# Four edge columns per product in the edge counts of a graph-attention stage

**Trace summary.** One profiled execution on the slowest core, in us unless ns is written; L12 is line 12 of the kernel. 1 busy time (PEld: TensorE's weight loads), 2 busy tenths in 40 slices (PEclk: granted clock), 3 DMA queues, 4 the chain that ended last, 5 costly groups with the idle time before them and its releaser, 6 DMA issues.

```text
span 1331.6 us, 16493 instructions
## 1 busy us (share of the span) xinstructions
PE 1049.6 (79%) x5062; PEld 642.2 (48%) x5062; DVE 775.1 (58%) x1501; ACT 440.4 (33%) x912; POOL 558.7 (42%) x578
## 2 busy tenths in 40 slices
PE   4749987878879778888997692968787686877996
PEld 3634433333333333334443682846565465655785
DVE  5545686676586776864887920334445344445568
ACT  3224453544444545542222320312121121211251
POOL 6325655565655656560000036254544545441011
PEclk9979888988989899989999576977888787787998
DMA  9425665566564556662101010001000010010002
GB/s 242 139 71 179 189 188 164 174 206 195 181 192 157 188 185 201 197 185 80 32 0 2 18 12 5 2 5 35 4 4 3 4 35 4 4 4 1 1 4 73
DMA packets 121521, 118.68 MB, mean 89 GB/s; under 512 B 41706, under 2 KB 108918, under 8 KB 121462
## 3 DMA queue, kind: packets, MB, share of 16 engines
q1 hardware_dynamic: 98678, 72.42, 18.4%
q0 software_dynamic: 22784, 45.57, 12.6%
HBM read 112.47 MB, written 5.46 MB: 89 GB/s over the span
## 4 chain that ended last, share of the span: by engine, by line
PE 45%; DVE 19%; another core or an unknown queue 15%; issue 13%; ACT 3%; DVEq 2%; POOL 1%; DMA 1%; SPq 0%; ACTq 0%
PE psum L951 8%; PE psum L940 7%; PE psum L822 7%; PE psum L809 5%; PE psum L920 4%; DVE psum L1378 3%; DVE x_rows L1809 2%; DVE high L1382 2%; PE psum L928 2%; DVE high L1386 2%; PE psum L855 2%; PE psum L862 2%; PE psum L832 1%; DVE high L1687 1%
## 5 line engine op out<-in xcount | busy, mean ns | idle before, releaser
L620 POOL DMA_INDIRECT high<-xn_rows,srci x336 | 319.0, 949 | 240.5 <-issue 101.1
L822 PE MATMUL psum<-high 128*64 128x512 f32 x672 | 214.1, 694 | 1.3 <-DVE high L1386 1.3
L951 PE MATMUL psum<-high 128*125 128x256 f32 x640 | 167.8, 412 | 36.7 <-issue 17.7
L809 PE MATMUL psum<-filter_weights,shared 54*128 54x256 f32 x672 | 120.9, 442 | 93.1 <-DVE high L1386 82.4
L652 POOL DMA_INDIRECT high<-source_rows,high x104 | 100.7, 968 | 190.0 <-DVE high L1651 162.0
L1678 DVE TENSOR_SCALAR parts<-iota,high 128x500 fp32r<-128x500 f32 x104 | 49.9, 480 | 215.6 <-remote 181.2
L951 PEld LDWEIGHTS psum<-high 128*125 128x125 f32 x640 | 129.7, 205 | 70.3 <-issue 31.1
L809 PEld LDWEIGHTS psum<-filter_weights,shared 54*128 54x128 f32 x672 | 71.8, 203 | 180.9 <-DVE high L1386 118.3
L940 PE MATMUL psum<-xT,high 128*128 (+1 forms) x640 | 145.9, 385 | 10.0 <-issue 8.3
L1105 ACT ACTIVATE high<-high 128x1024 f32<-128x1024 f32 x96 | 91.2, 950 | 182.9 <-DVE high L1382 111.1
L1378 DVE TENSOR_TENSOR psum<-psum,high 128x1024 f32<-128x1024 f32 x96 | 104.8, 1092 | 70.8 <-remote 43.1
(11 more groups left out here) (271 smaller groups left out, 1241.3 us busy)
## 6 DMA issues: line engine op xcount, KB each, us to landing
high<-in_ea SPq DMA_DIRECT2D x48, 896.0 KB
shared<-in_ea SPq DMA_DIRECT2D x96, 108.0 KB
high<-xn_rows,srci POOLq DMA_INDIRECT x336
high<-in_w SPq DMA_DIRECT2D x8, 512.0 KB
x_rows<-in_x SPq DMA_DIRECT2D x5, 448.0 KB
xn_rows<-low SPq DMA_DIRECT2D x5, 448.0 KB
out_rows<-x_rows SPq DMA_DIRECT2D x5, 448.0 KB
high<-source_rows,high POOLq DMA_INDIRECT x104
```

What stands on the lines that cost most here:

```text
L620: pool.indirect_dma_start(gath[j % DEPTH][:, t, :], None, xn_rows_d, bass.IndirectOffsetOnAxis(ap=srci[:, j, t:t + 1], axis=0)).then_inc(s ...
L809: ins = pe.matmul(bank[2 + s // 2][:, C * (s % 2):C * (s % 2) + C], feat[j % 2][r:r + 54, slot, :], wf[r:r + 54, :], start=True, stop=True)
L822: ins = pe.matmul(bank[j % 2][g, :], sel[j % 2][:, t, :], msgs[j % DEPTH][:, t, :], start=(t < 2), stop=(t >= CT - 2), skip_group_check=True)
L951: ins = pe.matmul(bank[4 + h][0:NB, C * b:C * b + C], hid[h][:, k, NB * b:NB * b + NB], W2s[e % 2][:, k, :], start=(k == 0), stop=(k == HM ...
```

**Timings so far.**

| What | Value |
|---|---|
| median of the runs | 1334.97 us (1322.37 to 1339.05) |
| the profiled execution | 1333.4 us, of which the span is 1331.6 us |
| PE busy | 1049.6 us (79%) |
| DVE busy | 775.1 us (58%) |
| POOL busy | 558.7 us (42%) |
| mean granted clock of PE | 0.873 |
| chain that ended last, by engine | PE 45%, DVE 19%, another core or an unknown queue 15%, issue 13% |

**Reference program.**

```python
h = (x_flat @ W_gat).reshape(M, HEADS, NUM_EXPERTS)          # M = 2500, 4 heads, 4 experts
e = leaky_relu(a_src[src] + a_dst[dst], 0.2)                 # per edge and head
ee = exp(e - segment_max(e, dst)[dst])
denom = segment_sum(ee, dst)
agg = segment_sum(h[src] * (ee / denom[dst])[:, :, None], dst) + b_gat
scores = layernorm(agg).reshape(M, HEADS, NUM_EXPERTS).mean(1)
... # top 2 of scores, softmax; out = sum of gate * (gelu(x @ W1 + b1) @ W2 + b2)
```

**Change tried.** The two digits of a destination get the bases 79 and 32 in place of 50 and 50: lower digit = destination modulo 32, upper digit = destination divided by 32 (0 to 78). Four edge columns stand side by side in the free dimension, so the one-hot of four lower digits has 32 x 4 = 128 columns and that of four upper digits 79 x 4 = 316. One matmul of 128 stationary and 316 moving columns multiplies all four with all four. The blocks in which the column numbers agree are the counts; the other twelve of the sixteen are not used. The 22 column quadruples of a round are split 6, 5, 6, 5 over its quarters. At the end the whole product, 128x316, is copied to SBUF, and four fp32 matmuls with columns of the identity pick and add the like blocks to 79x32. `digit_quads` takes the place of `digit_pairs`, in another tile's space, and is made by POOL later in the program.

```diff
-QT = 22
+QUADS = (6, 5, 6, 5)
-RB = 50
+LOWER = 32
+UPPER = -(-N // LOWER)
...
 # POOL: at the start, and after the second partition_all_reduce
-            pool.iota(digit_pairs[:, :, :], pattern=[[1, RB], [0, 2]], ...).then_inc(constants_made, 1)
+            pool.iota(digit_quads, pattern=[[1, UPPER], [0, 4]], ...).then_inc(digits_ready, 1)
...
 # PE
-            pe.matmul(bank[7][0:RB, 0:RB], zeros[:, 0:RB], zeros[:, 0:RB], start=True, stop=True,
+            pe.matmul(bank[7][:, 0:4 * UPPER], zeros[:, 0:P], zeros[:, 0:4 * UPPER], start=True, stop=True,
...
-                for t in range(QT):
-                    ins = pe.matmul(bank[7][0:RB, 0:RB], upper_hot[k % 2][:, t // 2, :, t % 2],
-                                    lower_hot[k % 2][:, t // 2, :, t % 2],
+                for t in range(QUADS[k]):
+                    ins = pe.matmul(bank[7][:, 0:4 * UPPER], lower_hot[k % 2][:, t].rearrange("p a s -> p (a s)"),
+                                    upper_hot[k % 2][:, t].rearrange("p a s -> p (a s)"),
                                     start=False, stop=True, skip_group_check=True)
...
             step(e, 0, False)
+            pe.wait_ge(counts_copied, 1)
+            by_column = pair_counts.rearrange("p (a s) -> p s a", s=4)
+            own_column = ident[:, :].rearrange("p (a s) -> p s a", s=4)
+            for s in range(4):
+                ins = pe.matmul(bank[7][0:UPPER, 0:LOWER], by_column[:, s], own_column[:, s], start=(s == 0), stop=(s == 3))
+            ins.then_inc(counts_added, 1)
...
             pe.wait_ge(value_sums_copied, 1)
+            pe.wait_ge(counts_taken, 1)
...
 # DVE
-                for buf, of in ((upper_hot[k % 2], cnt_upper), (lower_hot[k % 2], cnt_lower)):
-                    pairs = of[:, bass.ds(r * (4 * QT) + k * QT, QT)].rearrange("p (q s) -> p q s", s=2)
-                    ins = TT(buf, pairs.unsqueeze(2).broadcast_to((P, QT // 2, RB, 2)),
-                             digit_pairs[:, :, :].unsqueeze(1).broadcast_to((P, QT // 2, RB, 2)), ALU.is_equal)
+                q = QUADS[k]
+                for buf, of, d in ((upper_hot[k % 2], cnt_upper, UPPER), (lower_hot[k % 2], cnt_lower, LOWER)):
+                    quads = of[:, bass.ds(r * RCOLS + 4 * sum(QUADS[:k]), 4 * q)].rearrange("p (q s) -> p q s", s=4)
+                    ins = TT(buf[:, 0:q], quads.unsqueeze(2).broadcast_to((P, q, d, 4)),
+                             digit_quads[:, 0:d, :].unsqueeze(1).broadcast_to((P, q, d, 4)), ALU.is_equal)
...
+            dve.wait_ge(digits_ready, 1)
             logits(0, 0, 1)
...
-            dve.tensor_copy(pair_counts[0:RB, 0:RB], bank[7][0:RB, 0:RB]).then_inc(counts_copied, 1)
+            dve.tensor_copy(pair_counts, bank[7][:, 0:4 * UPPER]).then_inc(counts_copied, 1)
...
+            dve.wait_ge(counts_added, 1)
+            dve.tensor_copy(all_counts[0:UPPER, 0:LOWER], bank[7][0:UPPER, 0:LOWER]).then_inc(counts_taken, 1)
             dve.wait_ge(last_functions, 2)
             dve.wait_ge(counts_loaded, 16)
...
 # SP
-            sp.wait_ge(counts_copied, 1)
-            sp.dma_start(counts_d, pair_counts[0:RB, 0:RB]).then_inc(counts_stored, 16)
+            sp.wait_ge(counts_taken, 1)
+            sp.dma_start(counts_d, all_counts[0:UPPER, 0:LOWER]).then_inc(counts_stored, 16)
```

More of the change, by code:

```diff
@@ L78 @@
 KCAP = EC + 4 * G
-RB = 50
-CCOLS = 4 * QT * ROUNDS
+LOWER = 32
+UPPER = -(-N // LOWER)
+RCOLS = 4 * sum(QUADS)
+CCOLS = RCOLS * ROUNDS
 HID = 512
@@ L126, in build @@
         tails_d = nc.dram_tensor("tails", [2 * P, TAIL], F32).ap()
-        counts_d = nc.dram_tensor("counts", [RB, RB], F32).ap()
+        counts_d = nc.dram_tensor("counts", [UPPER, LOWER], F32).ap()
         segment_maxima_d = nc.dram_tensor("segment_maxima", [N, HEADS], F32).ap()
@@ L162, in build @@
         second_feature = sb("second_feature", [P, NW])
-        digit_pairs = sb("digit_pairs", [P, RB, 2], BF16)
+        digit_quads = second_feature[:, 0:2 * UPPER].bitcast(BF16).rearrange("p (a s) -> p a s", s=4)
+        pair_counts = second_feature[:, 2 * UPPER:6 * UPPER]
         cnt_upper = sb("cnt_upper", [P, CCOLS], BF16)
@@ L309, in build @@
         hid = [cut(high, o + i * HM * HALF, HM, HALF) for i in range(2)]; o += 2 * HM * HALF
-        upper_hot = [cut(high, o + i * QT * RB // 2, QT // 2, RB, 1, dt=BF16) for i in range(2)]; o += QT * RB
-        lower_hot = [cut(high, o + i * QT * RB // 2, QT // 2, RB, 1, dt=BF16) for i in range(2)]; o += QT * RB
+        upper_hot = [cut(high, o + i * 12 * UPPER, 6, UPPER, 2, dt=BF16) for i in range(2)]; o += 24 * UPPER
+        lower_hot = [cut(high, o + i * 12 * LOWER, 6, LOWER, 2, dt=BF16) for i in range(2)]; o += 24 * LOWER
         assert o <= 4096 + T * C, o
@@ L325, in build @@
         gates = cut(high, o, T, 4); o += T * 4
-        pair_counts = cut(high, o, 64); o += 64
+        all_counts = cut(high, o, 64); o += 64
         t1 = cut(high, o, T); o += T
@@ L447, in build @@
         counts_copied = sem("counts_copied")
+        counts_added = sem("counts_added")
+        counts_taken = sem("counts_taken")
+        digits_ready = sem("digits_ready")
         counts_stored = sem("counts_stored")
@@ L591, in _ @@
             pool.iota(iota[:, :], pattern=[[1, DW]], base=0, channel_multiplier=0,
-                      allow_small_or_imprecise_dtypes=True).then_inc(constants_made, 1)
-            pool.iota(digit_pairs[:, :, :], pattern=[[1, RB], [0, 2]], base=0, channel_multiplier=0,
                       allow_small_or_imprecise_dtypes=True).then_inc(constants_made, 1)
@@ L626, in _ @@
             pool.partition_all_reduce(ared[:, 0:1], small[:, 0:1], P, RMAX).then_inc(reduced_over_partitions, 1)
+            pool.iota(digit_quads, pattern=[[1, UPPER], [0, 4]], base=0, channel_multiplier=0,
+                      allow_small_or_imprecise_dtypes=True).then_inc(digits_ready, 1)
             pool.wait_ge(logits_reduced, 1)
@@ L794, in job @@
                     mixer(p, c - FOLDS)
-            pe.wait_ge(constants_made, 4)
+            pe.wait_ge(constants_made, 3)
             pe.wait_ge(window_bases_ready, 1)
@@ L1232, in _ @@
                 st.did(dve.memset(hmask[32 * g:32 * g + 32, 32 * g:32 * g + 32], 1.0))
-            dve.wait_ge(constants_made, 3)
+            dve.wait_ge(constants_made, 2)
             TT(both[:, :], ident[:, 0:WIN], ident[:, WIN:2 * WIN], ALU.add).then_inc(constants_made, 1)
@@ L1466, in _ @@
             dve.sem_inc(windows_measured, 1)
-            st.then(TS1(cnt_a, cnt_b, -0.5, 1.0 / RB, ALU.add, ALU.mult))
+            st.then(TS1(cnt_a, cnt_b, -0.5, 1.0 / LOWER, ALU.add, ALU.mult))
             st.then(TS1(cnt_a, cnt_a, -0.5, MAGIC, ALU.add, ALU.add))
             st.then(TS1(cnt_a, cnt_a, -MAGIC, None, ALU.add))
-            st.then(STT(cnt_b, cnt_a, -float(RB), cnt_b, ALU.mult, ALU.add))
+            st.then(STT(cnt_b, cnt_a, -float(LOWER), cnt_b, ALU.mult, ALU.add))
             st.did(dve.tensor_copy(cnt_upper[:, :], cnt_a))
```

2 lines of the change are left out of this document (1 added, 1 removed).

**Outcome.** The edit saved 2.8% of the run time.

The changed kernel takes 1293.94 us (median of four runs, 1289.12 to 1296.95) against 1332.06 us for the kernel before; the ratio is 0.972 (95% interval 0.964 to 0.979). Forecast were 1302 us and a range of 1257 to 1333. Some executions of any kernel are 1 to 2% longer throughout; the comparisons leave them out, and where too few others remain, single times are given without an interval.

What follows compares the result with a forecast made beforehand. The prediction took PE's late increments beside gathers as the bound. Its terms, -39.6 + 3.7 + 0.7 + 0.3 + 0.8 + 0.7, summed to -33.4 on 1333.4, giving 1300.0; with 1.6 for the median 1302 us, range 1257 to 1333.

Steps and rivals of the forecast that it cites:

- The bound: Expert stage: PE's increments arrive late, in order, only beside gathers; twelve microseconds per round go to them.
- Counts, in a gather: Expert rounds: DVE's stop moves from tile 2 to tile 4, ending at 22.2; period 29.4 for 33.0, -39.6 us.
- One-hots on DVE: Wider one-hots in the expert rounds: +0.7 us per round, hidden under DVE's waiting, so 0; without that cover 8 us.
- Counts, otherwise: PE's wide count matmuls outside the stall, 0.155 us each: +3.7 over eleven rounds, +0.7 for the last round.
- The end: After the last round: PE's eight short matmuls +0.8; counts' store and load before the scores, mostly caught by ACT waits, +0.7.
- B: Rival on the expert rounds: the stall goes altogether, period 25 us, total 1253, or 1209 at 21 us; chance 0.22.
- C: Rival on the expert rounds: the gather alone sets the delay, tile 2 still starts at 20 us; 1327; chance 0.25.
- D: Rival on the expert rounds: slower, delivery goes by elements written; tile 2 not told before gather's end; 1371; chance 0.08.

Runs made afterwards that it cites:

- pairs: Changed kernel with two edge columns per product in place of four, base 50 digits, 11 matmuls of 100x100 per quarter; 1304.1 us, ratio 0.976.
- quads_and_short: Changed kernel with 16 or 17 short matmuls added ahead of each quarter's wide ones, 22 count matmuls again; 1321.1 us, ratio 0.990.
- before_wide_onehot: Kernel before, with DVE's first one-hot of each quarter widened from 1100 to 1900 elements, PE's matmuls untouched; 1313.45 us, ratio 0.979.
- after_two_transfers: Changed kernel with gathers cut from 16 transfers to 2, output not the reference's; 1157.91 us, ratio 0.869 to the kernel before.
- the paced rounds: Rounds where POOL waits between parts of a gather for PE's sums: changed kernel 1245.5 us (fours), 1237.4 (pairs); kernel before 1273.2 (fours).
- after_order: Changed kernel with quarter 1's counts moved ahead of the first results matmuls in PE's step; single runs 1287.7 and 1300.7 us.
- after_paced_all: Changed kernel with POOL waiting ahead of pairs of transfers for PE's sums, the first two gathers included; 1230.6 us, ratio 0.924.

**Why the prediction was right, and where it was not.**

*The bound* was right: late increments of PE beside gathers. With gathers of two transfers the kernel before loses 12.6 us of a settled round and the changed one 9.1, and the change its gain.

*Counts, in a gather.* The stop moved from tile 2 to tile 4, as forecast, and ended near the gather's end: in the round shown 23.2 us behind its start in place of 22.2 forecast, in the last five at 19.3 to 23.2, with gathers of 20.4 to 21.5 us. The last four periods are 29.4, as forecast, the ten 29.0, a mean of uneven rounds. The reason given for tile 2 failed in its rate. "Increments come by the number of matmuls", at 1.5 to 1.9 per us, put pairs at 15 us and quads_and_short at 20, which came at 18.7 and 14.7; and in the kernel before itself the 24 matmuls of the round at 1019.14 took 2.9 us, where the two rounds that the rate was read from took 12.8 and 15.7. That tile 2 came at the 12 us forecast is in part luck: in the round shown quarter 0 began 9.5 us behind the gather in place of 7.2, and its 8 matmuls took 2.2 us to tile 2 in place of 4 to 5.

*One-hots on DVE* is the step that failed. They were priced as time on DVE, hidden, 0. Beside them POOL's transfers take longer, and before_wide_onehot, in which only that changed, has settled periods of 31.1 us in place of 33.3. So of the 3.9 us that a settled round gained, about 2.2 go with the wider one-hots if they are taken first, and the other 1.7 come when the 22 matmuls become 6 or 5 (31.1 to 29.4). The shares depend on that order: in pairs, with the narrow one-hots and half the matmuls, settled periods are 30.7, 2.6 less. Over all ten periods the first part is 1.1 of 4.0, since the early rounds of before_wide_onehot were still long. The total was met because the period goes with tile 4, which waits until about the gather's end whichever of the two frees tile 2.

*Counts, otherwise,* +3.7 and +0.7, were too dear: six wide matmuls take 0.70 us to the next start (1068.78 to 1069.48) and five 0.57 (1073.95 to 1074.52), 0.12 each in place of 0.155, against 0.68 for the 22 short ones. My price per column came from rows of f32 matmuls; the bf16 ones take 0.37 ns per column in place of 0.49. These terms are 0 to -1.

*The end* came out near the forecast by other parts. The score chain itself costs +0.9 for +0.7: the load is waited for 6.55 us (5.5 forecast at most), the square root's wait gave back 3.8 of 4.23 rather than 2, the exponential's next to nothing rather than all. That would leave 2.7 with the copy. The other 1.8 came back where no term had it, from instructions of the chain that are shorter than before (the first takes 0.24 us in place of 1.30); that is luck. The stretch ahead of it, with PE's eight matmuls, costs 1.8 for +0.8.

*The rivals.* B, no stop that lasts to the gather's end, is what after_two_transfers and the paced rounds show, not the change. C and D needed tile 2 at 20 us or later; it starts at 9.6 to 13.8.

**What to carry to other kernels.**

Where an engine waits for work that was done long ago, and the profile names nobody, look for what runs beside the wait, not ahead of it; here it was a queue issuing 16 indirect transfers without a pause, and letting it wait for the consumer's progress brought as much as the change (1273 against 1294 us), and both together 1237. A gain in one round can be lost in the next if the faster round lets two such bursts run together, so look at single rounds, not at their mean. An instruction that is hidden on its own engine may still move another one, in either direction.

**What the runs showed of the hardware that was not expected.**

- PE's increments arrive in time early in a gather and late from some point on until about its end, by 26 us where two gathers run together (874.1 to 900.0 in after_order). Where that point lies differs: in the kernel before the sum of tile 0, done by 9.0 us behind the gather at 1086.64, was told at 20.0; in the changed one the sum done by 11.4 us behind the gather at 1059.29 was told at 11.7. Why a start that is 0.9 us slower delays this by several microseconds stays open, and so does what holds the increments.
- The indirect transfer beside a DVE one-hot of 1900 bf16 elements takes 1.66 and 1.42 us, beside one of 1100 elements 1.25 and 1.01, and 0.94 without one.
- Before the expert stage even begins, the profiled runs, the longer one of after_paced_all aside, differ by 16 us: the first gather starts between 775 and 791 us, though no kernel here changes anything costly ahead of it. Distances from gather to gather separate kernels better than total times.
